# The early weights are issued only when the ids have landed, in an embedding and interaction kernel

## The edit

One line is added to the queue of the sync engine: before it issues the early weights, it waits until the ids' semaphore has reached 16, that is until all parts of the transfer of the ids have been reported.

```diff
         @block.sync
         def _(sp):
             sp.dma_start(ids_sb[:, :], ids[:, :]).then_inc(ids_in, 16)
+            sp.wait_ge(ids_in, 16)
             sp.dma_start(early_sb[:, :], early[:, :]).then_inc(early_in, 16)
             sp.wait_ge(work_drained, 1)
             sp.dma_start(late_sb[:, :], late[:, :]).then_inc(late_in, 16)
```

## The computation

```python
# e: [1024, 16, 256], row ids[:, f] of table f for each of the 16 features
e = jnp.stack([tbl_0[ids[:, 0]], ..., tbl_15[ids[:, 15]]], axis=1)
# three interaction layers
xk = x                                   # x = e
for i in range(3):
    z = jnp.einsum('bfe,bge->bfge', x, xk).reshape(B_, F_ * F_, E_)
    z = jnp.swapaxes(z, 1, 2)
    z = jnp.einsum('bcl,oc->bol', z, Ws[i]) + bs[i][None, :, None]
    z = jax.nn.relu(z)
    z = jnp.sum(z, axis=-1)
    outs.append(z)
    xk = jnp.broadcast_to(z[:, :, None], (B_, F_, E_))
h = jnp.concatenate([concatenate(outs, axis=1), dense_ctx], axis=1)
h = jnp.maximum(h @ W_top1 + b_top1, 0.0)
h = jnp.maximum(h @ W_top2 + b_top2, 0.0)
y = h @ W_top3
```

## Baseline

| what | value |
|---|---|
| median of 3 runs, lowest and highest | 63.71 us, 62.97 to 63.9 |
| the profiled execution, its own time | 63.82 us |
| its span on the slowest core (core 4) | 62.0 us |
| spans of cores 0 to 7 | 60.8, 60.3, 61.2, 60.7, 62.0, 60.2, 61.2, 61.5 us |
| ids, issue to landing, cores 0 to 7 | 2.22, 1.62, 1.77, 1.72, 2.55, 1.69, 2.48, 2.56 us |
| issue of the early weights (core 4), to landing | at 1.19 us, 3.5 us |
| one gather, issue to landing (core 4, median) | 2.8 us |
| granted TensorE clock, all cores | 1.000 |

### One profiled run, no edit

How to read it: one execution, slowest core, us unless ns; L and a number is a source line. 1 busy time by engine, 2 the same in 40 slices (tenths; PEclk the granted TensorE clock), 3 DMA queues, 4 the chain that set the end, 5 groups by cost and what they waited for, 6 DMA issues and landing times.

```text
span 62.0 us, 915 instructions; the slowest of 8 cores (60.2 to 62.0 us)
## 1 busy us (share of the span) xinstructions
PE 45.2 (73%) x354; PEld 22.2 (36%) x354; DVE 38.5 (62%) x57; ACT 23.5 (38%) x60; POOL 37.9 (61%) x36
## 2 busy tenths in 40 slices
PE   0000455544546499999999999999679979999960
PEld 0000132112211231332323324327445548978920
DVE  1000024579998999999999991000299999923230
ACT  5200222277833470041924303104437927932220
POOL 1076788768876889999999999600089267500000
DMA  0823333422443234000008910000000000000000
GB/s 0 53 79 85 85 98 108 132 85 85 122 124 93 85 111 129 13 0 0 0 11 253 404 38 0 0 11 0 0 0 0 0 5 5 0 0 0 11 0 0
DMA packets 1239, 3.44 MB, mean 56 GB/s; under 512 B 449, under 2 KB 594, under 8 KB 1106
## 3 DMA queue, kind: packets, MB, share of 16 engines
q0 software_dynamic: 768, 2.10, 11.7%
q1 hardware_dynamic: 466, 1.28, 7.4%
HBM read 3.38 MB, written 0.00 MB: 54 GB/s over the span
## 4 chain that ended last, share of the span: by engine, by line
PE 59%; POOL 19%; issue 8%; DMA 8%; DVE 2%; ACT 1%; ACTq 0%; DVEq 0%
PE work_bank L390 27%; POOL X L258 19%; PE turn_bank L430 14%; DMA ids_sb<-in_ids 4%; DMA X<-in_tbl,ids_sb 4%; PE turn_bank L367 3%; PE turn_bank L415 3%; PE turn_bank L505 3%; PE work_bank L462 2%; PE turn_bank L462 1%; PE turn_bank L404 1%; PE turn_bank L422 1%; DVE X L527 1%; PE turn_bank L488 1%; PE turn_bank L510 1%
## 5 line engine op out<-in xcount | busy, mean ns | idle before, releaser
L538 DVE TENSOR_TENSOR vec_pairs<-turn_bank,XT 128x1536 f32<-128x1536 f32 (+10 forms) x16 | 26.4, 1702 | 9.9 <-ACT XT L286 8.7
L367 PE MATMUL turn_bank<-early_sb,X 128*128 128x128 f32 x32 | 10.4, 435 | 13.5 <-DMA X<-in_tbl,ids_sb 13.5
L258 POOL DMA_INDIRECT X<-in_tbl,ids_sb x16 | 15.5, 966 | 7.7 <-issue 4.6
L264 POOL TENSOR_TENSOR pool_pairs<-XT 128x2048 f32<-128x2048 f32 (+2 forms) x5 | 15.6, 3153 | 0.1
L390 PE MATMUL work_bank<-vec_pairs,early_sb 128*32 128x512 f32 (+1 forms) x108 | 13.9, 607 | 0.0
L286 ACT ACTIVATE XT<-turn_bank 128x256 f32<-128x256 f32 x16 | 6.1, 382 | 18.3 <-PE turn_bank L367 16.9
L367 PEld LDWEIGHTS turn_bank<-early_sb,X 128*128 128x128 f32 x32 | 4.7, 202 | 20.7 <-issue 10.8
L251 POOL TENSOR_TENSOR X<-z,proj_pool 128x160 f32<-128x160 f32 (+4 forms) x9 | 6.2, 718 | 7.6 <-DVE z L548 5.5
L303 ACT ACTIVATE X<-X,late_sb 128x256 f32<-128x256 f32 x11 | 5.5, 502 | 1.9 <-POOL X L251 1.7
L295 ACT ACTIVATE relued<-work_bank,early_sb 128x512 f32<-128x512 f32 x4 | 2.7, 682 | 8.3 <-PE work_bank L390 8.3
L390 PEld LDWEIGHTS work_bank<-vec_pairs,early_sb 128*32 128x32 f32 x108 | 3.7, 119 | 5.3 <-issue 5.0
(11 more groups left out here) (57 smaller groups left out, 29.1 us busy)
## 6 DMA issues: line engine op xcount, KB each, us to landing
late_sb<-in_late SPq DMA_DIRECT2D x1, 1044.0 KB, 5.8
X<-in_tbl,ids_sb POOLq DMA_INDIRECT x16, 2.8
early_sb<-in_early SPq DMA_DIRECT2D x1, 190.5 KB, 3.5
ids_sb<-in_ids SPq DMA_DIRECT2D x1, 8.0 KB, 2.5
mlp_a<-in_dense_t SPq DMA_DIRECT2D x1, 8.0 KB, 5.5
out_y<-y SPq DMA_DIRECT2D x1, 0.5 KB
```

The lines of the kernel that those rows point to most:

```text
L258: pool.indirect_dma_start(X[:, f, :], None, tables[f][:, :], bass.IndirectOffsetOnAxis(ap=ids_sb[:, f:f + 1], axis=0)).then_inc(gathered[f ...
L264: pool.tensor_tensor(pool_pairs[:, at:at + n, :], XT[:, k:k + 1, :].to_broadcast([P, n, HB]), XT[:, j:j + n, :], ALU.mult).then_inc(pool_d ...
L367: last = pe.transpose(turn_bank[f % TB][:, P * h:P * h + P], X[:, f, P * h:P * h + P], ident)
L538: vec.tensor_tensor(vec_pairs[:, at:at + n, :], turn_bank[k % TB][:, None, 0:HB].to_broadcast([P, n, HB]), XT[:, j:j + n, :], ALU.mult).th ...
```

## Expected

The prediction took the kernel to be bound, where the change acts, by the start of the gathers; of at most 0.8 us on the slowest core it expected 0.7: 63.71 - 0.7 = 63.0 us, range 62.4 to 63.8.

## Measured

The edit saved 0.67% of the run time.

With the wait the kernel takes 63.22 us (median of 20 executions, 62.62 to 64.3) against 63.66 us before (20 executions), a ratio of 0.9933 with a 95% interval of 0.9908 to 0.9959: 0.4 us faster, clear of the noise and well inside 2%. Disturbed executions, in which the cores of one die run longer, are left out of every ratio here, but not out of the medians.

A forecast was written before the change was run, and what follows sets the result against it.

The forecast's parts named there:

- the chain begins with the ids: GpSimd's gathers: they follow the ids without a usable gap, so the whole chain gains what the ids gain, 0.85 us on core 4.
- what makes them late: Ids on cores 0, 4, 6, 7: last packets run among the early weights'; held back, all cores see about 1.7 us.
- the cost: Early weights issued at about 2.5 us land at 6.0, first gather in at about 5.5; first turn near 6.1, not 6.64.
- the delay is made up: TensorE and VectorE: a first turn half a microsecond late for its gather is made up within two turns.
- the gain of the slowest core: Core 4 goes from 62.0 to about 61.2 us, core 2 took 61.2 too: at most 0.8 us, 0.7 expected.

## Afterwards

### Why the prediction was right, and where it was wrong

**Main cause.** With one wait added to the sync engine's queue the kernel went from 63.66 to 63.22 us (ratio 0.9933, 0.9908 to 0.9959), because the ids land earlier. Before, the 190.5 KB of early weights were issued right behind the 8 KB of ids in the same queue, and on four of eight cores the ids took 2.22 to 2.56 us to land; with the wait all eight take 1.59 to 1.79. Kernels with the same queues and matmuls added on TensorE, two without the wait and two with it, bear it out: with the plain ones that makes 2.2 us or more on 12 of 24 cores without the wait, and 1.59 to 1.83 us on all 24 with it. GpSimd starts the chain of gathers with them, and the chain from them to the contractions has no slack: in the mean the ids land 0.41 us earlier and the contractions start 0.49 us earlier. That sharing the queue is needed for the late ids was shown by moving the weights to ScalarE's queue with no wait at all, issued at 1.02 us instead of 1.19: ids after 1.60 to 1.80 us on all cores and a ratio of 0.9932. It is not enough by itself: with only 64 KB of the weights behind the ids in their queue, and the rest held back, the ids are prompt too.

**Right: the chain begins with the ids, and the late cores gain over 0.8 us of it.** Predicted were 1.7 us on all cores and 0.85 less on core 4, which gained 0.82; measured is a mean of 1.67, from 2.08. On core 4 the first gather moved from 3.56 to 2.74 us, and the thirteenth, the last that the first contractions wait for, by 0.79.

**Half right: what makes them late.** The prediction took it that the last packets of the ids run among those of the weights. No packet does: on core 4 the ids' are over at 2.01 us and the weights' begin at 2.24. It is the last 6 of the 16 increments of the ids' semaphore that come late, at 2.83 to 3.28 us, while some packets of the weights stall, the longest of each core for 1.1 to 2.3 us. Neither happens with the weights in another queue. The stalls alone don't make the ids late, as two cores with prompt ids have as many of them as core 4. With only 64 KB of the weights behind the ids in the same queue, that transfer stalls, but the ids land after 1.60 to 1.72 us. In three transfers back to back two of eight cores are late by less. What stalls the second transfer, and what holds the increments, stays open.

**Wrong in both terms, near by luck: the cost.** The weights were to need 3.5 us again and to hold the first turn until 6.1, with the first gather in after 2.8. Alone in their queue the weights need 2.4 to 2.6 us and are in at 5.0 on core 0. The first gather, under way together with them, takes 3.3 to 3.9 us, and it is what the first turn waits for, at 6.29 us on core 0 and 6.25 to 6.64 on all. The two errors cancel. That the delay is made up was argued rightly: on core 0 both first turns run in one piece of 1.41 us, and VectorE still idles 0.95 us ahead of its second product (0.32 us ahead of the third on core 2, the tightest). With the weights in ScalarE's queue the first turn starts at 5.70 to 5.89 us, and the contractions start no earlier (21.28 us in the mean against 21.29).

**Mis-sized: the gain of the slowest core.** Predicted were 0.7 us (63.0), measured 0.44 (63.22). The prediction subtracted the late ids of core 4, with core 2 as the limit, and took the rest of each span for fixed. It is not. Between the start of the contractions and their 33rd contraction matmul the 16 cores of the two profiles need 5.77 to 7.23 us, since TensorE changes from half to full rate at another moment on each (16 contraction matmuls take 3.57 us at the one and 1.85 at the other), and all that follows takes 32.72 to 32.85 us. In the profiled execution core 0 got its ids 0.58 us earlier and ended 0.6 us later (61.4 instead of 60.8), as this stretch went from 5.93 to 7.23 us. So the slowest core is often not the one with late ids. Over 19 executions before (those taken beside the run with ScalarE's queue) and 17 with the wait the slowest core's span went from 61.85 to 61.30 us, and the mean of all cores from 60.91 to 60.68.

**Open.** The mean core gained 0.23 us, with ids that are 0.41 earlier in the profiled execution. The contractions start 0.49 us earlier in it, so nothing is lost up to there; the stretch in which TensorE changes its rate took 6.43 us in the mean on the 8 cores before and 6.68 on the 8 with the wait. Whether an earlier start makes it longer is not shown. On 24 cores with prompt ids (three kernels) it took 6.54 us on average, 0.11 more than before, where single cores differ with a standard deviation of 0.35 to 0.54 us. That is too little to name a loss. Keeping TensorE busy ahead of the contractions with added matmuls was to decide it. It didn't: on some cores ScalarE stopped for several us and the clock fell after that, and on the others the limit moved to VectorE.

### What to carry to other kernels

Where one small transfer starts the whole kernel, look at its landing on every core, not at the median: half of the cores had 2.2 to 2.6 us and the others 1.6 to 1.8 for the same 8 KB, and in other executions it was not the same cores. Put the next large transfer in another queue, or wait for the small one; both gave the same 0.4 us here. The gain of the slowest core is smaller than that of the core that improves most, when each core also has a delay of its own that differs between executions.

### What the runs showed that was not expected

- A transfer issued 0.46 us behind another in the same queue stalled: 190.5 KB took 3.2 to 4.4 us to land on the eight cores before, and 2.4 to 2.6 alone in the queue or on ScalarE's queue at almost the same moment.
- The gathers follow each other at another pace on even and odd cores. Two rows of the timeline with the wait, core 0 and then core 7:

```profile
5.38 0.95 POOL L259 DMA_INDIRECT X<-in_tbl,ids_sb  x1 [0.30 <-issue]
...
5.33 0.95 POOL L259 DMA_INDIRECT X<-in_tbl,ids_sb  x1 [0.27 <-issue]
```

  The pause is 0.30 us on one and 0.27 on the other. The thirteenth gather is issued 15.34 us after the first on core 4 and 14.90 us after it on core 7, a difference of 0.44 us. Over 17 executions the even cores take 60.86 us on average and the odd ones 60.49.
- With added matmuls on zeros ahead of the contractions the kernel became 13 us slower, and 5 to 6 us with an eighth of their columns. On the slow cores ScalarE first stopped for several us (7.58 on one) ahead of copies whose input was ready, TensorE then stood too (5.01 us there), and the granted clock fell to 0.50 behind that. So the lower mean clock, 0.93 to 0.98 on these cores in the profiled executions, came after the stop, and what stops ScalarE is not known.
